# Regrouping the mixes and the small copies of a token-shift time-mix stage across the seam between two groups of sequences

**Profiler page.** How to read it: one execution, slowest core, us unless ns; L and a number is a source line. 1 busy time by engine, 2 the same in 40 slices (tenths; PEclk the granted TensorE clock), 3 DMA queues, 4 the chain that set the end, 5 groups by cost and what they waited for, 6 DMA issues and landing times.

```text
span 3131.8 us, 41273 instructions
## 1 busy us (share of the span) xinstructions
PE 2970.3 (95%) x14832; PEld 2313.4 (74%) x14832; DVE 1842.0 (59%) x2694; ACT 1195.6 (38%) x2584; POOL 527.7 (17%) x363
## 2 busy tenths in 40 slices
PE   6898999999696999999999999999999999999899
PEld 3445454454475888888888887878888888888787
DVE  6988979889575444446444446464444554444644
ACT  4233242332343443434443434344434344343432
POOL 2655636556000000001000001010000000000100
PEclk8999999999898999999999999999999999999999
DMA  4001010000224111111111111121111111111011
GB/s 130 21 11 41 7 45 7 19 29 0 96 80 161 65 45 45 31 53 37 54 37 54 37 50 54 40 78 54 37 54 37 54 38 33 51 36 44 27 50 58
DMA packets 54721, 148.84 MB, mean 48 GB/s; under 512 B 6128, under 2 KB 7664, under 8 KB 53520
## 3 DMA queue, kind: packets, MB, share of 16 engines
q1 hardware_dynamic: 51760, 143.88, 13.9%
q0 software_dynamic: 2880, 3.94, 0.7%
HBM read 131.28 MB, written 12.58 MB: 46 GB/s over the span
## 4 chain that ended last, share of the span: by engine, by line
PE 65%; DVE 2%; ACT 1%; issue 0%; DMA 0%; ACTq 0%; DVEq 0%
PE ca_ps L60 19%; PE ca_ps L62 19%; PE ca_ps L61 18%; PE ca_ps L1907 4%; PE ca_ps L1923 4%; PE ca_ps L1915 2%; PE ca_ps L1949 1%; DVE ca_stats L68 0%; DVE ca_xres L1684 0%; DVE ca_ctx_lo L1715 0%; DMA ca_xres<-in_ctxT 0%; DVE ca_wq_lo L1642 0%; ACT ca_sk L1600 0%; ACT L1600 0%; DVE ca_h_lo L1709 0%
## 5 line engine op out<-in xcount | busy, mean ns | idle before, releaser
L1684 DVE TENSOR_TENSOR ca_xres<-ca_xres,ca_ps 128x512 f32<-128x512 f32 x384 | 264.1, 688 | 243.4 <-PE ca_ps L62 238.4
L1471 ACT ACTIVATE ca_pr<-ca_ps,ca_nb 128x129 f32<-128x129 f32 x512 | 182.4, 369 | 511.2 <-DVE ca_nb L1667 511.0
L60 PE MATMUL ca_ps<-ca_h_hi,ca_wq_hi 128*128 128x512 f32 x768 | 312.7, 407 | 4.8 <-DVE ca_h_lo L1709 4.3
L606 DVE TENSOR_TENSOR_SCAN tm_xn<-tm_wd,tm_vb 128x512 f32<-128x512 f32 x256 | 298.5, 1208 | 8.6
L62 PE MATMUL ca_ps<-ca_h_hi,ca_wq_lo 128*128 128x512 f32 x768 | 302.4, 394 | 0.0
L61 PE MATMUL ca_ps<-ca_h_lo,ca_wq_hi 128*128 128x512 f32 x768 | 300.3, 391 | 0.0
L60 PE MATMUL ca_ps<-ca_wv_hi,ca_ctx_hi 128*128 128x256 f32 x1024 | 298.0, 291 | 0.0
L62 PE MATMUL ca_ps<-ca_wv_hi,ca_ctx_lo 128*128 128x256 f32 x1024 | 287.6, 281 | 0.0
L61 PE MATMUL ca_ps<-ca_wv_lo,ca_ctx_hi 128*128 128x256 f32 x1024 | 287.3, 281 | 0.0
L1424 POOL TENSOR_TENSOR ca_dv<-ca_bvr 128x256 f32<-128x256 f32 x32 | 23.7, 742 | 1453.7 <-DVE ca_v L1652 1443.7
L60 PE MATMUL ca_ps<-ca_wo_hi,ca_ct_hi 128*128 128x512 f32 x640 | 253.5, 396 | 0.2 <-DVE ca_xres L1684 0.2
(11 more groups left out here) (244 smaller groups left out, 6213.5 us busy)
## 6 DMA issues: line engine op xcount, KB each, us to landing
ca_sq<-in_wq SPq DMA_DIRECT2D x49, 512.0 KB, 5.5
ca_so<-in_wo SPq DMA_DIRECT2D x48, 512.0 KB, 3.6
ca_sk<-in_wk SPq DMA_DIRECT2D x33, 512.0 KB, 6.5
ca_sv<-in_wv SPq DMA_DIRECT2D x32, 512.0 KB, 3.7
ca_bvr<-in_bvb SPq DMA_DIRECT2D x32, 256.0 KB, 3.9
tm_xq<-in_x SPq DMA_DIRECT2D x16, 256.0 KB, 2.6
tm_xres<-in_x SPq DMA_DIRECT2D x4, 1024.0 KB, 5.2
x_dram<-tm_xres SPq DMA_DIRECT2D x4, 1024.0 KB, 4.6
```

Of the source, the lines that this page charges most:

```text
L60: pe.matmul(out, lhs[0], rhs[0], start=first, stop=False)
L606: v.tensor_tensor_scan(state[t % 2][:, d, :], wd[:, g].rearrange("p b t -> p (b t)"), pair[:, d, :], 0.0, ALU.mult, ALU.add).then_inc(scan ...
L1471: ins = act.activation(pr[hd][:, b, :], ps[:, BANK_SC + b // 2, o:o + KW], ACT.Exp, bias=nbs[hd][:, b:b + 1], scale=SCALE, accum_out=sms[h ...
L1684: v.tensor_tensor(xres[U.h][:, U.quad * 4 + b, :], xres[U.h][:, U.quad * 4 + b, :], ps[:, BANK_O + b % 2, :], ALU.add).then_inc(o_out, 1)
```

**Starting point.**

| what | value |
|---|---|
| median of 3 runs | 3132.1 us (3131.85 to 3133.62) |
| the profiled execution | 3133.62 us, span 3131.8 us |
| PE busy | 2970.3 us, 95% |
| DVE busy | 1842.0 us, 59% |
| ACT busy | 1195.6 us, 38% |
| POOL busy | 527.7 us, 17% |
| DVE scan L606, 256 times, mean | 298.5 us, 1208 ns; idle before it 8.6 us |
| DVE multiplication by the key L601, 128 times, mean | 155.0 us, 1211 ns; idle before it 12.1 us, by ACT L447 |

**Computes.**

```python
def _L0_xattn_ref(x, state, ...):            # 16 sequences of 128 tokens, 512 channels, 32 heads of 16
    xn = _ln(x, ln1_w, ln1_b)
    sx = _token_shift(xn, state[:, i1])
    xxx = jnp.tanh((xn + sx * maa_x) @ maa_w1).reshape(b, l, 5, 1, EXTRA_MAA)
    xxx = jnp.matmul(xxx, maa_w2).reshape(b, l, 5, E)
    x5 = xn[:, :, None] + sx[:, :, None] * (maa_stack + xxx)
    w = jnp.exp(-jnp.exp(time_decay + jnp.tanh(x5[:, :, 1] @ decay_w1) @ decay_w2))
    r = x5[:, :, 3] @ Wr.T
    k = x5[:, :, 0] @ Wk.T
    v = x5[:, :, 2] @ Wv.T
    g = jax.nn.silu(x5[:, :, 4] @ Wg.T)
    def step(s, rkvw):                       # scanned over the tokens
        r_t, k_t, v_t, w_t = rkvw
        a = k_t[:, :, :, None] * v_t[:, :, None, :]
        out = jnp.einsum('bhk,bhkd->bhd', r_t, u * a + s)
        return (a + w_t[:, :, :, None] * s, out)
    ...                                      # group norm of the scanned output
    x = x + att * g @ Wo.T
```

**Patch.** It reorders instructions and changes no arithmetic. On PE the mixes (3, 2) and (3, 3) move from the body into `joint`, among the last output matmuls, the mixes (4, 0) and (5, 0) are issued ahead of stage (2, 0), and every decay matmul comes behind its own chunk of stage 2. On DVE the residual adds come behind the mixes (3, c) instead of ahead of them. On ACT the copy hi(4, 3) comes behind all evacuations of stage 3, and the first receptance copy ahead of the first initial state instead of behind it.

```diff
--- before.py
+++ after.py
@@ -431,15 +431,13 @@
                     if j == 3:
                         value_hi(3)
                     for f in range(EC):
-                        if j == 3 and f == 2:
-                            hi(q, 4, 3)
                         evacuate(j, f)
-                    if j == 2:
-                        hi(q, 3, 3)
+                    hi(q, j + 1, 3)
                     if j == 2:
                         decay(3)
                     if first and j == 2:
                         split_w(2)
+                receptance(0)
                 act.wait_ge(s0_in, q * 16 + 16)
                 for t in range(STEPS):
                     act.wait_ge(vb_full, q * STEPS + (t + 1))
@@ -448,7 +446,7 @@
                     for f in range(EC):
                         if t == 8 * f + 1:
                             bonus(f)
-                        if t == max(8 * f - 3, 0):
+                        if f > 0 and t == 8 * f - 3:
                             receptance(f)
                         if t == min(8 * f + 9, STEPS - 1):
                             gate(f)
@@ -543,9 +541,10 @@
                 tile = xg if j == 5 else xf
                 v.tensor_tensor(quad3(tile[:, c, :]), quad3(mx[n % 2][:]), xn[:, c, :, 1:L + 1], ALU.add).then_inc(xf_ready, 1)
 
-            def mixes(q, j):
-                for c in range(EC):
-                    mix(q, j, c)
+            def early_mixes(q):
+                for j in range(1, 4):
+                    for c in range(EC):
+                        mix(q, j, c)
 
             def hidden_lo(q):
                 v.wait_ge(hl_hi, q * 2 + 1)
@@ -623,10 +622,8 @@
                 gated(q, 3)
                 hidden_lo(q + 1)
                 hidden_lo_last(q + 1)
-                mixes(q + 1, 1)
-                mixes(q + 1, 2)
+                early_mixes(q + 1)
                 residual(q)
-                mixes(q + 1, 3)
 
             def closing(q):
                 gated(q, 2)
@@ -649,9 +646,7 @@
             v.wait_ge(w_hi_ready, 3)
             v.tensor_tensor(lora2p[32:64, 0:4, :], raw_lora2[32:64], lora2p[32:64, 0:4, :], ALU.subtract)
             v.tensor_tensor(lora2p[32:64, 4:5, :], raw_lora2_last[32:64], lora2p[32:64, 4:5, :], ALU.subtract).then_inc(w_ready, 1)
-            mixes(0, 1)
-            mixes(0, 2)
-            mixes(0, 3)
+            early_mixes(0)
             split_w(1)
             body(0, True)
             joint(0)
@@ -815,19 +810,16 @@
                     if half == 1:
                         ins.then_inc(g_full, 1)
 
+                mix(q, 4, 0)
+                mix(q, 5, 0)
                 stage(2, 0)
-                mix(q, 3, 2)
-                mix(q, 3, 3)
+                decay(0)
                 for c in range(1, EC):
-                    decay(c - 1)
                     stage(2, c)
-                    mix(q, 4, c - 1)
-                    mix(q, 5, c - 1)
-                decay(3)
-                stage(3, 0)
-                mix(q, 4, 3)
-                mix(q, 5, 3)
-                for c in range(1, EC):
+                    decay(c)
+                    mix(q, 4, c)
+                    mix(q, 5, c)
+                for c in range(EC):
                     stage(3, c)
                 receptance(0, 0)
                 if first:
@@ -902,14 +894,17 @@
                 decay_in(n, 2)
                 mix(n, 2, 1)
                 decay_in(n, 3)
+                mix(n, 2, 2)
                 output(q, 2, 3)
-                mix(n, 2, 2)
+                mix(n, 2, 3)
                 output(q, 3, 0)
-                mix(n, 2, 3)
-                for b in range(1, 4):
-                    output(q, 3, b)
                 mix(n, 3, 0)
+                output(q, 3, 1)
                 mix(n, 3, 1)
+                output(q, 3, 2)
+                mix(n, 3, 2)
+                output(q, 3, 3)
+                mix(n, 3, 3)
 
             def opening():
                 for c in range(EC):
@@ -936,8 +931,8 @@
                 decay_in(0, 3)
                 mix(0, 2, 2)
                 mix(0, 2, 3)
-                mix(0, 3, 0)
-                mix(0, 3, 1)
+                for c in range(EC):
+                    mix(0, 3, c)
 
             def closing(q):
                 for b in range(4):
```

**Forecast.** The prediction took the DVE-bound scan loop, whose first step moves the end: +3.2 us net on PE and +3.3 on ACT make +6.5 a group, times four 24 us, so 3156 us, 8 in 10 between 3146 and 3163.

**Outcome.** The kernel now needs 0.95% more time.

The changed kernel takes 3162.27 us (median; 3157.83 to 3163.33 over 4 runs) against 3131.97 us before: ratio 1.0095, 95% interval 1.0078 to 1.0112, or 30.3 us slower. The profiled execution's span is 3162.6 us against 3131.8 us. DVE (1843.4 us), ACT (1194.7) and POOL (525.4) were busy as long as before to within 2.3 us. PE was busy 2991.8 us instead of 2970.3 with the same 14832 matmuls, at a mean granted clock of 0.976 of full speed instead of 0.984. So the time was lost in waits and, on PE, in slower matmuls.

What follows compares the result with a forecast made beforehand.

Steps and rivals of the forecast that it cites:

- The loop as the place where delay counts: Time-mix stage, 32-step scan loop of each group: DVE idles almost nowhere (8.6 and 12.1 us), so its start moves the end.
- Stage(2,0) 5.4 us later: Start of stage(2,0) on PE: mix(5,0) and the first residual add wait for DVE's mixes (3,c), +5.4 us.
- 2.2 us given back: PE behind stage(2,0) and stage(3,0): mixes and wait shrink to the decay matmul, saving 1.7 and 0.5 us.
- ScalarE's 3.3 us: ACT before the loop: receptance copy ahead of the initial state, +2.2 us, and later hi copy, 1.07 us; together +3.3.
- Times four: All four groups: +6.5 us for a group, some less where waits overlap, times four 24 us, carried through to the end.
- The way to about 3123 us: Rival: earlier mixes shorten the small copies' chain, something else holds stage(2,0); 1.7 and 0.5 us saved four times; faster 0.03.

**Why the prediction was right, and where its terms were off.**

The forecast was 3156 us (3146 to 3163), slower; measured were 3162.27 us, near the upper end, 30.3 us slower instead of 24. The mechanism held. What came out too small is the sum over the four groups.

**Main cause, shown.** The loop of 32 steps is bound by DVE, and in each of the four groups the change lets it start later, for two separate reasons of about equal size. (1) ScalarE copies the first receptance ahead of setting the first state. That copy needs the last low half from POOL and PE's last receptance matmuls, and the queue behind it waits too; DVE stood idle 4.37 us instead of 1.19 ahead of the fourth loop. These moves alone on the old kernel cost 12.9 us (3145.28), taking them back from the new one returned 13.9 us (3148.38). (2) The first matmuls of the value product, stage(2,0), start later, as they stand behind more mixes. On DVE the residual adds come behind four more mixes, and stage(2,0) writes the PSUM banks that the adds read; on PE it stands behind mixes that wait for the same DVE work. From the end of a loop to stage(2,0) it took 41.5 to 41.7 us instead of 36.4 to 36.6. PE's and DVE's new order with the old ScalarE order cost 16.0 us. The two runs add up to 28.9 of 30.3 us; in the traces, with the spread of the opening taken out, to 27.4 of the 28.0 us by which the fourth loop starts later.

**The loop as the place where delay counts: right.** The prediction said that DVE hardly idles in the loop, so that its start moves the end. The fourth loop began 28.2 us later and its last scan ended 28.5 us later. The four loops together took 1.0 us longer (484.2 against 483.2), which was no term of the prediction.

**Stage(2,0) 5.4 us later, held by the early mixes and by the residual adds: right.** It was 5.1 in groups 2 to 4 and 5.9 in the first. The prediction named both holders for every group. In groups 2 to 4 the adds alone suffice: with the two early mixes put back behind stage(2,0) the stretch kept its 41.5 us and PE idled 2.98 us until the residual add. With the adds then moved ahead of two of DVE's mixes it fell by 2.8 us, and the kernel took 3149.60 us instead of 3160.72. The first group has no residual adds; there the mixes hold it. From mix(3,1), the last that stood ahead of it before the change, to stage(2,0) it took 5.82 us with four mixes between, 2.95 with two, 0.11 with none.

**2.2 us given back by the closer order of decay matmuls and mixes: right at full clock, missed where the clock fell.** From stage(2,0) to the receptance matmuls the second group went from 30.65 to 28.12 us, 2.5 less, and the third, where the clock was down for a part of it in both kernels, from 32.23 to 29.62. In the fourth group it was 1.1 less, and in the first the stretch grew by 1.6 us.

**ScalarE's 3.3 us: right in groups 2 to 4.** Measured were 3.07, 3.07 and 3.00, and 1.7 in the first. The prediction added 2.2 for the receptance copy and 1.07 for the later hi(4,3), the copy that the receptance needs. In the fourth group the receptance copy began 6.03 us behind the first of the receptance matmuls instead of 5.08, which is 0.95 for hi(4,3) and leaves 2.05 for the copy. The first part exists only with the second: with only the receptance copy put back the kernel took 3147.78 us and the stretch was 3.67 us as before. ScalarE's queue runs in program order in these traces: the state copy, whose own data were ready, came only when the receptance copy had started. By that the trace agrees with the Trainium skill, "PSUM — Partial Sum Buffer", section "Engine vs sequencer instructions", which calls ScalarE's queue strictly first in, first out.

**Times four: the step that was too small.** The prediction took 6.5 us for every group and rounded the 26 down to 24. The second and third groups took 5.6 and 5.9, but the first 9.2 and the fourth 7.4, 28.2 in all. What was missing is above all the clock of PE. In the fourth group PE had been busy 5.86 of the 8 us ahead of stage(2,0), against 8.00 of 8 before the change, and the granted clock of stage(2,0) was 0.64 of full speed: matmuls of 0.63 us, then 0.39, and 4.4 us instead of 3.4. From stage(2,0) to the receptance matmuls that group took 29.58 us, the second, at full clock, 28.12: 1.5 us. In the first group PE had been busy 3.38 of the 8 us ahead, behind the four mixes, and the first 6.0 us from stage(2,0) ran at 0.50; the stretch to the receptance matmuls grew from 29.38 to 30.98 us, where that of the second group shrank by 2.5. Here too the clock takes away what the closer order gives.

That PE's clock follows how busy the engine has lately been is what the Trainium skill states in "TensorE: Matmul & The Clock Gate", section "What's actually happening". The traces of the fourth group agree: 1.2 GHz at the start of stage(2,0) after the sparse seam, 2.4 GHz after the full one. They also show that it isn't certain: the changed kernel's second group kept 1.00 with the same seam (busy 6.00 of 8), and so did the first group of the kernel before (6.03 of 8), so no fixed price a group can be given.

**The way to about 3123 us, that earlier mixes pay off: fell.** The closer order saved 2.5 us in the second group, but it is bought with 5.1 us of waiting ahead of it.

What stays open: the last 2.3 us. The unchanged rest of the kernel was that much longer in this pair of profiles, but over all the kernels it varied between 2341.5 and 2347.5 us from profile to profile, so nothing ties it to the change. The opening varies too: mix(3,1) of the first group, with the same program ahead of it, began between 50.8 and 54.2 us. That bounds how far single times can be read. In the two profiles compared above it began at 54.0 and 54.2, so 5.7 of the 5.9 us by which the first stage(2,0) came later belong to the change.

**What to carry to other kernels.**

An operation moved ahead in an engine's queue brings all its waits with it: before a copy is put ahead of the one that releases the bottleneck, follow the copy's own chain to its end, here a split, a subtraction and three matmuls for one copy of 0.6 us. A block of adds that frees PSUM banks for the next matmuls should stand ahead of work that those matmuls do not need, and so should the matmuls themselves. And where a reordering leaves PE waiting in small pieces, price the matmuls behind the gap at either clock, not only the gap.

**What the runs showed of the hardware that was not expected.**

Small waits, none above 0.9 us in the fourth group's seam of the changed kernel, went with a lower clock: PE busy 5.86 of 8 us ahead, then 0.64 of the full clock through stage(2,0). With both ScalarE moves undone, PE's order unchanged, the clock was down there as well (busy 6.03 of 8, then 0.66), and with mix(4,0) and mix(5,0) behind stage(2,0) more so (busy 4.92 of 8, then 0.50). Where PE was busy 7.66 or 8.00 of 8 us it stayed at 1.00. But it also stayed at 1.00 twice with PE as little busy: in the second group of the changed kernel (6.00 of 8) and in the first of the kernel before (6.03 of 8).

With the residual adds two mixes sooner on top of that, the way from the first loop's start to the fourth's was 10.4 us shorter (588.57 against 598.97 us), though the three stretches from a loop's end to stage(2,0) had only shrunk by 8.3 us together. The stretch from stage(2,0) to the receptance matmuls, now at 1.00, was 2.5 us shorter in the fourth group and 1.3 in the second. In the third it was 1.2 longer: DVE stood still for 3.88 us ahead of one mix, with no cause that the profile shows.
